# One value product of 512 columns a step in place of two of 256

### What is the reference?

```python
def split(y):
    return y.reshape(b, l, N_HEADS, d_head).transpose(0, 2, 1, 3)
q = split(x @ W_q.T)
k = split(x @ W_k.T)
v = split(x @ W_v.T)
attn = jax.nn.softmax(scale * jnp.einsum('bnqd,bnkd->bnqk', q, k), axis=-1)
o = jnp.einsum('bnqk,bnkd->bnqd', attn, v)
```

### What was edited?

The value product used to be cut in two halves of 256 query columns, with a maxima tile behind each, in all steps but the first and the last key tile of a chunk. Now every step makes it in one block of 512 columns in the place of the first half. The place of the second half is empty; the maxima tile behind it stays, so that two tiles follow each other.

```diff
-                def values(i, s, half):
+                def values(i, s):
                     c, kt = s // KT, s % KT
-                    cols = slice(half * CH // 2, (half + 1) * CH // 2)
-                    whole = kt in (0, KT - 1)
-                    if whole:
-                        if half == 1:
-                            return
-                        cols = slice(0, CH)
-                    if half == 0:
-                        if s in (0, 2):
-                            pe.wait_ge(v_staged, 2 * i + (1 if s == 0 else 2))
-                        if kt == 0:
-                            pe.wait_ge(av_out, 2 * i + (c + 1))
-                        pe.wait_ge(exp_done, (i * STEPS + s) * 2 + 4)
+                    if s in (0, 2):
+                        pe.wait_ge(v_staged, 2 * i + (1 if s == 0 else 2))
+                    if kt == 0:
+                        pe.wait_ge(av_out, 2 * i + (c + 1))
+                    pe.wait_ge(exp_done, (i * STEPS + s) * 2 + 4)
                     for j in range(JH):
-                        last = nc.tensor.matmul(ps[32 * j:32 * j + 32, AV_BANK, cols],
-                                                v_aug[:, kt, j, :], probs[:, s % 2, j, cols],
+                        last = nc.tensor.matmul(ps[32 * j:32 * j + 32, AV_BANK, :],
+                                                v_aug[:, kt, j, :], probs[:, s % 2, j, :],
                                                 start=kt == 0, stop=kt == KT - 1)
-                    if half == 1 or whole:
-                        last.then_inc(av_done, 1)
+                    last.then_inc(av_done, 1)
...
                         for part in range(4):
-                            if part >= 2:
-                                values(i, s, part - 2)
+                            if part == 2:
+                                values(i, s)
+                            elif part == 3:
+                                pass
                             elif s + 1 < STEPS:
                                 scores(i, cur, s + 1, part)
```

### What does the profiler show before the change?

One profiled execution on the slowest core, in us unless ns is written; L12 is line 12 of the kernel. 1 busy time (PEld: TensorE's weight loads), 2 busy tenths in 40 slices (PEclk: granted clock), 3 DMA queues, 4 the chain that ended last, 5 costly groups with the idle time before them and its releaser, 6 DMA issues.

```text
span 882.3 us, 14176 instructions
## 1 busy us (share of the span) xinstructions
PE 788.9 (89%) x4562; PEld 400.5 (45%) x4562; DVE 629.7 (71%) x953; ACT 484.5 (55%) x583; POOL 141.4 (16%) x108
## 2 busy tenths in 40 slices
PE   5839979999999999999999988989999789887885
PEld 3626212323333233333322223777777567565773
DVE  4757986888888888888888233556566765878863
ACT  3524005666666666666666786455556564546552
POOL 3544920010100101001010100741202001100010
PEclk9969658999999999999999998999999999989996
DMA  6273393162542536235203313221000000000001
GB/s 217 72 143 111 69 216 81 55 98 69 113 95 74 83 111 96 70 97 110 73 9 83 108 21 104 61 72 48 1 1 1 0 1 1 25 0 1 25 1 48
DMA packets 43062, 58.72 MB, mean 67 GB/s; under 512 B 23952, under 2 KB 31504, under 8 KB 39248
## 3 DMA queue, kind: packets, MB, share of 16 engines
q1 hardware_dynamic: 43024, 58.23, 27.3%
HBM read 44.77 MB, written 13.24 MB: 66 GB/s over the span
## 4 chain that ended last, share of the span: by engine, by line
PE 68%; DVE 14%; ACT 7%; issue 5%; DMA 2%; POOL 2%; SPq 1%; ACTq 0%; DVEq 0%
PE ps L1468 14%; PE ps L1426 14%; PE ps L1443 11%; PE ps L291 8%; PE ps L292 8%; PE ps L293 8%; DVE tile_max L1096 3%; DVE std L1184 2%; ACT probs L831 2%; PE ps L1481 2%; DVE amax L1254 1%; DVE ht L1268 1%; PE ps L1549 1%; DMA k_st<-d_qk 1%; DVE xn L1038 1%
## 5 line engine op out<-in xcount | busy, mean ns | idle before, releaser
L1096 DVE TENSOR_REDUCE tile_max<-ps 128x1 f32<-128x512 f32 x512 | 337.4, 688 | 66.7 <-PE ps L1426 64.6
L831 ACT ACTIVATE probs<-ps 128x1024 f32<-128x1024 f32 x256 | 250.4, 1023 | 182.2 <-PE ps L1443 181.6
L1426 PE MATMUL ps<-k_st,q_st 96*128 (+1 forms) x512 | 203.3, 409 | 12.5 <-DVE tile_max L1096 7.6
L1443 PE MATMUL ps<-q_st,k_st 99*128 (+1 forms) x512 | 154.6, 387 | 8.6 <-ACT probs L831 7.3
L1468 PE MATMUL ps<-probs,v_aug 128*32 128x256 f32 (+1 forms) x1792 | 156.4, 427 | 0.4 <-ACT probs L831 0.4
L1426 PEld LDWEIGHTS ps<-k_st,q_st 96*128 (+1 forms) x512 | 47.2, 97 | 174.4 <-issue 101.8
L1443 PEld LDWEIGHTS ps<-q_st,k_st 99*128 (+1 forms) x512 | 47.4, 99 | 79.0 <-issue 21.4
L1468 PEld LDWEIGHTS ps<-probs,v_aug 128*32 128x32 f32 x1792 | 37.1, 109 | 69.1 <-issue 56.0
L731 POOL COPY v_aug<-v_all 128x128 f32 (+1 forms) x16 | 5.9, 398 | 349.7 <-PE ps L1468 349.4
L291 PE MATMUL ps<-up_hi,n_hi 128*128 128x512 f32 x128 | 55.7, 435 | 4.1 <-DVE ht L1244 4.0
L291 PE MATMUL ps<-n_hi,ffn_hi 128*128 128x512 f32 x128 | 54.2, 423 | 0.8 <-issue 0.8
(11 more groups left out here) (170 smaller groups left out, 1102.0 us busy)
## 6 DMA issues: line engine op xcount, KB each, us to landing
hyp_w<-in_hyp SPq DMA_DIRECT2D x16, 1024.0 KB, 4.9
d_qk<-parts SPq DMA_DIRECT2D x16, 384.0 KB, 2.6
q_st<-d_qk SPq DMA_DIRECT2D x48, 128.0 KB, 4.3
k_st<-d_qk SPq DMA_DIRECT2D x48, 128.0 KB, 7.4
unit_raw<-in_ffn SPq DMA_DIRECT2D x8, 384.0 KB, 3.3
x_t<-in_x SPq DMA_DIRECT2D x4, 512.0 KB, 7.7
d_o<-av_sb SPq DMA_DIRECT2D x64, 32.0 KB
d_r<-den_inv SPq DMA_DIRECT2D x32, 64.0 KB, 1.8
```

Source lines behind the costliest of these rows:

```text
L831: nc.scalar.activation(probs[:, s % 2, 2 * pair:2 * pair + 2, :], ps[:, ST_BANK + 2 * pair:ST_BANK + 2 * pair + 2, :], ACT.Exp, scale=SCAL ...
L1096: nc.vector.reduce_max(tile_max[:, n:n + 1], ps[:, max_bank(quad, n), :], AX.X).then_inc(max_done, 1)
L1426: nc.tensor.matmul(ps[:, max_bank(quad, n), :], stack(q_st, slot, ROWS, j * S + qt_ * P, P), stack(k_st, slot, ROWS, j * S + half * CH, CH ...
L1443: last = nc.tensor.matmul(ps[:, ST_BANK + j, :], stack(k_st, slot, MROWS, j * S + kt * P, P), stack(q_st, slot, MROWS, j * S + c * CH, CH) ...
```

### How long did it take before?

| what | value |
|---|---|
| timed runs, median (lowest to highest) | 885.29 us (883.27 to 886.51) |
| the profiled execution, first to last instruction (span) | 882.3 us |
| TensorE matmuls, busy | 788.9 us (89%) |
| VectorE, busy | 629.7 us (71%) |
| ScalarE, busy | 484.5 us (55%) |
| GpSimd, busy | 141.4 us (16%) |
| value product (line 1468), 256 columns | 1536 records, 121.4 us busy |
| value product (line 1468), 512 columns | 256 records, 35.0 us busy |
| maxima on VectorE (line 1096) | 512, 337.4 us busy |
| TensorE clock granted, 150 to 450 us | 1.00 of full speed |

### Did it help?

Run time went up by 0.98%.

| kernel | median | lowest to highest | span of the profiled execution |
|---|---|---|---|
| before | 886.51 us | 883.27 to 888.92 us (5 runs) | 882.3 us |
| changed | 894.80 us | 891.34 to 896.61 us (5 runs) | 889.5 us |

The changed kernel takes 1.0098 of the time before (95% interval 1.0069 to 1.0126): about 8 us slower. The two profiled executions differ by 7.2 us.

What follows compares the result with a forecast made beforehand. TensorE was taken to set the attention loop's pace, with VectorE keeping up before the change. Plain steps +10 us, hypernetwork steps -3.5, last quad perhaps -0.5, quad closes +1: about +7 us, so 892 us, range 887 to 898.

Steps and rivals of the forecast that it cites:

- The whole product is cheaper on TensorE: Attention loop, TensorE alone: whole product and two tiles take 1.54 us against 1.79 us split, about 0.25 us less.
- the price of a whole step: Ordinary attention-loop steps: VectorE's 0.70 us comes onto the chain, so a whole step takes 3.24 us, 0.15 us more than split.
- VectorE's four maxima at 2.8 us a step: Ordinary split step before the change: four maxima of 0.70 us each, hidden by two banks behind the next product.
- Ten ordinary steps at +0.15 us: Plain steps, ten in each of six quads and seven in the seventh: 67 x 0.15 = +10 us.
- two with the hypernetwork product at -0.25 us: Fourteen steps, two per quad, where the 1 us hypernetwork product lets VectorE catch up: 14 x -0.25 = -3.5 us.
- the 1 us that the prediction set aside for VectorE's small operations at a quad's close: At each quad's close VectorE's small operations lie closer to the chain: estimated +1 us in all.
- the terms for the loop: Attention loop: +10 us for plain steps, -3.5 us for steps with the hypernetwork product, +1 us for quad closes.
- a rhythm in which a row of whole steps hides the maximum: Rival, attention loop: VectorE's reduction stays hidden, 0.25 us saved in all 81 steps, 20 us less, 865 us; chance of faster 0.07.
- The 0.5 us forecast as a gain in the last quad: The last quad and the seventh's last steps, which have no tiles, may give a gain of 0.5 us.

### Why was the prediction right?

The prediction was 892 us, slower, with a range of 887 to 898 us; the kernel took 894.8 us against 886.5 us. In what follows the chain is the work and the waits that ended last, followed back from the end of the program. A split step is one with the value product in halves; an ordinary step is one that doesn't end with the hypernetwork product (`generate`, 1 us of TensorE). The main cause of the slowdown is that taking the maxima tile out from between the two halves puts one of VectorE's maxima, 0.70 us, onto TensorE's chain in every ordinary step: the step grows from 3.09 to about 3.23 us. Moving that tile alone, with the two halves of 256 kept, gave 892.2 us and steps of 3.23 us. Keeping the block of 512 and moving the tiles, two ahead of it and two behind, gave 885.9 us and steps of 3.09 us.

**The whole product is cheaper on TensorE.** The prediction took this from the chain of the kernel before: 1.79 us for the halves with their two tiles, 1.54 us for the whole and two tiles. It held. Where VectorE has time, behind the hypernetwork product, the step fell from 4.19 to 3.94 us. And with the maxima cut to half their columns, so that VectorE no longer set the step, the kernel with whole products was 11.7 us faster than the one with halves (865.8 against 877.5 us).

**The gain is eaten by the wait for a bank.** The prediction read the price of a whole step, 3.24 us, from the few steps that already had the whole product, and took it for all. This was the decisive step, and it held: 3.21 to 3.23 us in a row of such steps. The mechanism is as it was put. During the 1.00 us of the value product VectorE finishes what it has and pauses for 0.6 us. Then two tiles come at once; the tile after them needs the bank of the first and can't start until that one's maximum of 0.70 us has been taken. TensorE has the second tile and a score pair to make meanwhile, so it stands idle for only 0.21 us; but the tile that waited then takes 0.38 us in the chain in place of 0.22 us. Together that is 0.37 us, against the 0.25 us that the whole product saves, and 3.09 - 0.25 + 0.37 = 3.21 us agrees with the measured 3.21 to 3.23 us. The prediction put VectorE's four maxima at 2.8 us a step; back to back they take 2.6 us, and nothing in its sum hung on it. In a split step a tile arrives in the middle of the value product, VectorE pauses 0.20 us twice, and the chain holds nothing but products.

**The sum.** Ten ordinary steps at +0.15 us and two with the hypernetwork product at -0.25 us make +1.0 us for each full quad; five quads measured +1.11 us each. The rest fits the 1 us that the prediction set aside for VectorE's small operations at a quad's close: the chain there now passes through them, where before it held only products. Three steps around a close grew from 9.41 to 10.00 us, 0.14 us more than three times 0.15 us, and 0.14 us in each of seven quads is 1 us.

The two profiles differ by 7.2 us, the medians by 8.3 us; the forecast was 7. That the total comes so close is partly luck. At the last hypernetwork product of the seventh quad the changed kernel was 6.3 us behind (488.15 against 481.84 us), less than the 7.5 us that the terms for the loop add up to: in that quad the whole steps took 3.15 us and not 3.24. The other 0.9 us of the profiles' difference came behind that point, where a gain was forecast.

**The strongest way to be wrong** was a rhythm in which a row of whole steps hides the maximum, and the kernel comes out at 865 us. The six ordinary steps in a row between two hypernetwork products show none in the chain: each has its 0.70 us. The step came down only with another order of the tiles (two ahead of the whole product and two behind, 3.09 us) or with maxima over half of the columns (2.96 us), not with a longer row.

**What did not come as said.** The 0.5 us forecast as a gain in the last quad can't be seen. From the last `generate` of the seventh quad to the end the changed kernel took 889.5 - 488.15 = 401.4 us against 882.3 - 481.84 = 400.5 us. In that stretch one load of the softmax sums took 5.83 us in place of 3.84 us in the chain, and the granted clock fell to its lower level at other places (on the mean 0.83 of full speed from 527 to 547 us before, 0.95 from 503 to 535 us and 0.91 from 535 to 555 us after; TensorE had been busy for 27.6 of the 30 us ahead of the fall before, and for 27.7 of the 32 us from 503 to 535 us after). The chain there runs mostly through ScalarE, transfers and other products and through few value products, so a cheaper value product had little to shorten. Nothing was run to settle whether any of that belongs to the change. The same holds for the order with two tiles ahead of the whole product and two behind, which was 2.8 us ahead of the kernel before at that point (479.01 against 481.84 us) and 1.8 us behind at the end of the profiled execution (884.1 against 882.3 us).

The Trainium skill, on the page "TensorEngine Tiling (Array Packing)", section "PSUM Bottleneck", warns that once tiling has made TensorE faster, copying results out of PSUM may become the bottleneck. It bears on this case only in part. The chain does hold 0.70 us of a PSUM reader, but what VectorE reads are the tiles that use the array's full width and not the tiled value product; and four maxima fit into a step of 3.09 us, so here the limit lay in when VectorE got its tiles and not in how many.

### What carries over to other kernels?

A product placed between two halves of another may be there for the engine that reads it: before joining the halves, look at what the reader does during the joined block, and how many banks it has to work ahead. If the kernel already contains a few instances of the new form, their period in the chain of waits is the best forecast of the rest, better than a sum of TensorE's durations: that sum gave a gain of 0.25 us a step, and the period a loss of 0.15 us. When two buffers are all there is, the order of the work decides how much of a reader with 2.6 us of work in a 3.1 us step shows in its length.

### What was not expected of the hardware?

Two value products of 256 columns back to back took 1.00 us, the same as one of 512. So the whole saving of 0.25 us came from going between the value product and a maxima tile once less, and nothing from the longer block. A maxima tile behind a value product takes 0.32 to 0.34 us in the chain, behind another tile or a score pair 0.22 us; and the two halves take 0.57 us each with a tile between them, where back to back they take 0.50 us each.

The Trainium skill, on the page "TensorEngine Tiling (Array Packing)", section "Key Properties", says that a change of the tiling mode drains TensorE. The value product uses 32 columns of the array for each head and the tiles its full width (128*32 and 96*128 in the trace's rows), and the trace agrees with a cost at each change: by the times above 0.14 us into the value product (2 x 0.57 - 1.00) and 0.10 us out of it (0.32 - 0.22). The value product is also float32 and the tiles bfloat16, and no run here tells the two apart or shows what the cost consists of.

A maximum of 128 x 256 took 0.42 us where one of 128 x 512 took 0.69 us: halving the columns saved 0.27 us, so by these two numbers some 0.15 us, an estimate, does not shrink with the columns.
